# GpSimd makes six blocks of key parts later: none in the matrix memory layer, two in the expert rounds, four between the units of the causal layer

## The diff under test

The two blocks of the matrix memory layer move behind it, the four blocks there shift by two, so that blocks 6 to 9 are made between it and the experts. Blocks 10 and 11 are made in the expert rounds. Blocks 12 to 15 are made in halves in the causal layer, after GpSimd's own work of units 8 to 15: the first two steps in an even unit, the last two and the store in the next. SyncE loads expert 9 and the keys of units 0 and 1 later, and waits for the stored blocks at units 16 and 19 of the causal layer rather than ahead of it. The counts that others wait for follow.

```diff
-    LOADED = (80, 80, 48, 96, 96, 64)
+    LOADED = (80, 80, 32, 96, 96, 48)
...
-    UP_LOADED = {2: ("l0_in", 48), 3: ("block_in0", 160), 4: ("block_in1", 160), 5: ("w0_in", 96), 6: ("block_in1", 224), 7: ("w0_in", 144)}
-    DOWN_LOADED = {4: 128, 5: 192, 6: 256, 7: 304}
+    UP_LOADED = {2: ("l0_in", 64), 3: ("block_in0", 160), 4: ("block_in1", 160), 5: ("w0_in", 96), 6: ("block_in1", 224), 7: ("w0_in", 144)}
+    DOWN_LOADED = {4: 112, 5: 176, 6: 240, 7: 288}
...
         self.load(sp, dram, 8, "block_in2")
+        early.store(sp, 10)
+        sp.wait_ge(s("l0_proj"), 5)
+        sp.dma_start(k.moe.ap, moe).then_inc(s("w0_in"), 16)
+
+    def late_sync(self, sp, dram, early, causal):
+        s = self.k.s
         for slot in range(2):
             sp.wait_ge(s(f"split_out{slot}"), 64)
         sp.wait_ge(s("early_product"), 2 * 8)
-        self.load(sp, dram, 9, "block_in2")
-        for u in range(2):
-            causal.load_keys(sp, u)
-        early.store(sp, 10)
-        sp.wait_ge(s("l0_proj"), 5)
-        sp.dma_start(k.moe.ap, moe).then_inc(s("w0_in"), 16)
-
-    def late_sync(self, sp, dram, early):
-        s = self.k.s
+        self.load(sp, dram, 9, "l0_in")
         sp.wait_ge(s("block_y"), 4)
         self.load(sp, dram, 10, "l0_in")
         early.stored(sp, early.LATE)
         self.load(sp, dram, 11, "l0_in")
         self.load(sp, dram, 12, "block_in0")
+        for u in range(2):
+            causal.load_keys(sp, u)
         sp.wait_ge(s("block_y"), 5)
         self.load(sp, dram, 13, "block_in0")
...
-    BEFORE_MLSTM, BEFORE_MLP, BEFORE_EXPERTS = 6, 8, 12
+    BEFORE_MLP, BEFORE_EXPERTS, BEFORE_CAUSAL = 6, 10, 12
...
+    def half(self, pool, o, n, second):
+        k, (i, b, c), part = self.k, self.BLOCKS[n], self.parts[n % 2]
+        key = k.kt[:, i * 512 + (b * DC + c) * M:][:, 0:512]
+        if second:
+            o.step(pool.tensor_copy(part[:, 1], self.rest))
+            o.step(pool.tensor_tensor(part[:, 2], self.rest, part[:, 1], ALU.subtract))
+            self.store(pool, n)
+        else:
+            pool.wait_ge(k.s(f"split_out{n % 2}"), 16 * (n // 2))
+            o.step(pool.tensor_copy(part[:, 0], key))
+            o.step(pool.tensor_tensor(self.rest, key, part[:, 0], ALU.subtract))
...
             if t == 8:
                 pool.sem_inc(s("queries"), 1)
+            if 8 <= t < 16:
+                split.half(pool, o, split.BEFORE_CAUSAL + (t - 8) // 2, t % 2)
...
         found_sync()
-        for slot in range(2):
-            sp.wait_ge(k.s(f"split_out{slot}"), 8 * len(Split.BLOCKS))
         sp.wait_ge(k.s("l0_proj"), 6 + ROUNDS)
         for u in range(2, 32):
             if u >= 4:
                 sp.wait_ge(*self.at("keys_queries", 2 * (u - 3)))
+            if u in (16, 19):
+                for slot in range(2):
+                    sp.wait_ge(k.s(f"split_out{slot}"), (96, 128)[u == 19])
             self.load_keys(sp, u)
...
-            split.gpsimd(pool, o, 0, split.BEFORE_MLSTM)
+            split.gpsimd(pool, o, 0, split.BEFORE_MLP)
             Norm.gpsimd(k, pool, o, 1)
             Mlstm.gpsimd(k, pool, o, 0, 1)
-            pool.wait_ge(s("l0_hin"), 1)
-            split.gpsimd(pool, o, split.BEFORE_MLSTM, split.BEFORE_MLP)
             Mlstm.gpsimd(k, pool, o, 1, 3)
             split.gpsimd(pool, o, split.BEFORE_MLP, split.BEFORE_EXPERTS)
             Norm.gpsimd(k, pool, o, 2)
             pool.wait_ge(s("block_up"), 7)
-            split.gpsimd(pool, o, split.BEFORE_EXPERTS, len(split.BLOCKS))
-            n1.gpsimd(pool, o)
+            split.gpsimd(pool, o, split.BEFORE_EXPERTS, split.BEFORE_CAUSAL)
+            n1.gpsimd(pool, o, split)
```

More of the change, by code:

```diff
@@ L558, in load_found_down @@
         if t >= 5:
-            sp.wait_ge(self.k.s("block_in2"), 64 + 64 * (t - 4))
+            sp.wait_ge(self.k.s("block_in2"), 48 + 64 * (t - 4))
         self.load_found(sp, dram, t, 1024, 512, "block_in2")
@@ L577, in groups, with early_sync @@
         return range(3 if t == ROUNDS - 1 else 4)
-    UP_LOADED = {2: ("l0_in", 48), 3: ("block_in0", 160), 4: ("block_in1", 160), 5: ("w0_in", 96), 6: ("block_in1", 224), 7: ("w0_in", 144)}
-    DOWN_LOADED = {4: 128, 5: 192, 6: 256, 7: 304}
-    def early_sync(self, sp, dram, moe, early, causal):
+    UP_LOADED = {2: ("l0_in", 64), 3: ("block_in0", 160), 4: ("block_in1", 160), 5: ("w0_in", 96), 6: ("block_in1", 224), 7: ("w0_in", 144)}
+    DOWN_LOADED = {4: 112, 5: 176, 6: 240, 7: 288}
+    def early_sync(self, sp, dram, moe, early):
         k, s = self.k, self.k.s
@@ L1690, in gpsimd, with store @@
             o.step(pool.tensor_tensor(part[:, 2], self.rest, part[:, 1], ALU.subtract))
-            pool.dma_start(self.scratch[b * DC + c].rearrange("a p m -> p a m")[:, :, i * 512:i * 512 + 512], part).then_inc(s(f"split_out{n % 2}"), 16)
+            self.store(pool, n)
+    def store(self, pool, n):
+        i, b, c = self.BLOCKS[n]
+        pool.dma_start(self.scratch[b * DC + c].rearrange("a p m -> p a m")[:, :, i * 512:i * 512 + 512],
+                       self.parts[n % 2]).then_inc(self.k.s(f"split_out{n % 2}"), 16)
+    def half(self, pool, o, n, second):
[4 more added lines that the diff above has]
+            o.step(pool.tensor_tensor(part[:, 2], self.rest, part[:, 1], ALU.subtract))
+            self.store(pool, n)
+        else:
+            pool.wait_ge(k.s(f"split_out{n % 2}"), 16 * (n // 2))
+            o.step(pool.tensor_copy(part[:, 0], key))
+            o.step(pool.tensor_tensor(self.rest, key, part[:, 0], ALU.subtract))
 class Keys:
@@ L1801, in steps_of_second, with gpsimd @@
             yield lambda: self.spread(pool.tensor_copy, 1, parts, i)
-    def gpsimd(self, pool, o):
+    def gpsimd(self, pool, o, split):
         k, s = self.k, self.s
@@ L3155, in _ @@
                 gated.load(sp, dram["blocks"], n)
-            experts.early_sync(sp, dram["experts"], dram["moe"], early, n1)
+            experts.early_sync(sp, dram["experts"], dram["moe"], early)
             sp.wait_ge(s("block_y"), 1)
@@ L3162, in _ @@
                 gated.load(sp, dram["blocks"], n)
-            experts.late_sync(sp, dram["experts"], early)
+            experts.late_sync(sp, dram["experts"], early, n1)
             def parts(to, source, n, loaded):
```

## What the kernel has to compute

```python
x = x + _L0_xattn_ref(_layernorm(x), ctx_2048, mask_BxS2_bk0)
x = x + _L0_attn_ref(_layernorm(x), ...)     # matrix memory layer, then a gated MLP
x = x + _L0_ffn_ref(_layernorm(x), ...)      # router, top 2 of 16 experts, one shared expert
x = x + _L1_xattn_ref(_layernorm(x), ctx_2048, ctx_2048)   # the causal layer
...
def _mha(q, k, v):                           # causal layer: 16 heads of 16, 2048 keys
    qh = q.reshape(B, Sq, HEADS, hd).transpose(0, 2, 1, 3)
    kh = k.reshape(B, Sk, HEADS, hd).transpose(0, 2, 1, 3)
    vh = v.reshape(B, Sk, HEADS, hd).transpose(0, 2, 1, 3)
    scores = jnp.einsum('bhqd,bhkd->bhqk', qh, kh) / math.sqrt(hd)
    causal = ki <= qi                        # qi starts at Sk - Sq
    scores = jnp.where(causal[None, None], scores, MASKED_BIAS)
    attn = jax.nn.softmax(scores, axis=-1)
    return jnp.einsum('bhqk,bhkd->bhqd', attn, vh)
```

## Baseline

| what | value |
|---|---|
| median of 3 runs | 1087.01 us (1085.42 to 1088.35) |
| profiled execution, its own time | 1087.82 us |
| its span in the trace | 1086.0 us |
| PE, DVE, ACT, POOL busy in the span | 1008.1, 703.9, 501.2, 238.6 us |
| share of the chain that ended last: PE, DVE, DMA, POOL | 76%, 12%, 3%, 1% |
| means of GpSimd's four steps of a block (L1687 to L1690) | 610, 1175, 783, 1248 ns |
| mean of issuing its store (L1691) | 806 ns |
| expert rounds | about 164 to 221 us |
| causal layer | about 227 to 352 us |
| DMA share and rate, 176 to 192 us | 1.02 to 1.03, 407 to 421 GB/s |
| DMA share and rate, 148 to 164 us | 0.44 to 0.54, 151 to 222 GB/s |
| blocks 12 to 15 made by GpSimd | 165.8 to 187.8 us |

### Its profile

The page is one execution under the profiler, slowest core; times in us unless marked ns, Lnnn a source line. Parts: engine busy times, 40 slices in busy tenths (PEclk is TensorE's granted clock), DMA queues, the critical chain, the costliest instruction groups (busy, mean ns, idle before and its releaser), DMA issues.

```text
span 1086.0 us, 23469 instructions
## 1 busy us (share of the span) xinstructions
PE 1008.1 (93%) x9600; PEld 800.5 (74%) x9600; DVE 703.9 (65%) x1352; ACT 501.2 (46%) x889; POOL 238.6 (22%) x361
## 2 busy tenths in 40 slices
PE   8999898788999889999989899999999999999886
PEld 3755674446677547777765789999999999999764
DVE  3746355376886478888545776776666576777466
ACT  3242222245776358888764533433323223332384
POOL 4630527012132000000012511210010133332120
PEclk9999998999999999999999999999999999999997
DMA  9761869667663426000141000131111122100000
GB/s 381 299 235 71 307 241 352 223 195 207 184 160 99 162 79 209 2 2 2 41 155 40 1 1 21 40 117 40 41 58 39 57 63 68 59 21 11 1 2 11
DMA packets 42202, 116.66 MB, mean 107 GB/s; under 512 B 4592, under 2 KB 13296, under 8 KB 40432
## 3 DMA queue, kind: packets, MB, share of 16 engines
q1 hardware_dynamic: 38192, 103.56, 28.4%
q0 software_dynamic: 2752, 9.44, 2.5%
q10 hardware_dynamic: 1152, 2.16, 0.5%
HBM read 99.94 MB, written 15.20 MB: 106 GB/s over the span
## 4 chain that ended last, share of the span: by engine, by line
PE 76%; DVE 12%; issue 4%; ACT 3%; DMA 3%; SPq 1%; POOL 1%; DVEq 0%; ACTq 0%; POOLq 0%
PE ps L2588 11%; PE ps L2545 10%; PE ps L1734 6%; PE ps L2102 6%; PE ps L2443 4%; PE ps L2432 4%; PE ps L440 3%; PE ps L2093 3%; PE ps L1890 3%; PE ps L1901 3%; PE ps L433 3%; PE ps L1397 2%; DMA arena<-experts_in 2%; PE ps L1389 2%; PE ps L1742 1%
## 5 line engine op out<-in xcount | busy, mean ns | idle before, releaser
L2588 PE MATMUL ps<-arena 128*128 128x129 f32 x1024 | 126.6, 276 | 1.7 <-DVE xn L2775 1.7
L2588 PEld LDWEIGHTS ps<-arena 128*128 128x128 f32 x1024 | 119.6, 191 | 2.5 <-ACT arena L2694 2.1
L2028 DVE TENSOR_REDUCE st<-ps 128x1 f32<-128x512 f32 x128 | 82.4, 686 | 22.9 <-PE ps L1890 21.1
L2727 DVE TENSOR_REDUCE probT<-ps 128x128 f32<-128x1024 f32 x64 | 82.6, 1290 | 21.9 <-PE ps L2545 12.8
L2205 DVE CUSTOM_DVE_ANT_0 arena<-ps,arena 128x1024 f32<-128x1024 f32 x64 | 75.8, 1223 | 21.7 <-PE ps L2093 18.4
L2694 ACT ACTIVATE arena<-arena 128x1024 f32<-128x1024 f32 x64 | 71.1, 1111 | 27.4 <-DVE arena L2739 27.4
L2667 ACT COPY w<-ps 128x128 f32<-128x128 f32 x32 | 8.5, 266 | 160.0 <-PE ps L2554 160.0
L1975 ACT ACTIVATE arena<-ps 128x1024 f32<-128x1024 f32 x64 | 65.8, 1030 | 32.8 <-PE ps L1901 31.8
L2739 DVE TENSOR_TENSOR arena<-ps,probT 128x1024 f32<-128x1024 f32 x64 | 79.6, 1286 | 1.1
L2102 PEld LDWEIGHTS ps<-const,arena 128*128 128x128 f32 x512 | 54.8, 141 | 31.5 <-issue 24.3
L170 POOL TENSOR_SCALAR small<-small 128x4 f32<-128x4 f32 (+1 forms) x44 | 13.3, 303 | 285.8 <-DVE small L2482 152.8
(11 more groups left out here) (511 smaller groups left out, 2016.8 us busy)
## 6 DMA issues: line engine op xcount, KB each, us to landing
arena<-ctxT_in SPq DMA_DIRECT2D x28, 512.0 KB, 4.1
arena<-experts_in SPq DMA_DIRECT2D x16, 768.0 KB, 6.1
arena<-experts_in SPq DMA_DIRECT2D x15, 512.0 KB, 8.8
key_parts<-w POOLq DMA_DIRECT2D x16, 384.0 KB, 6.6
arena<-key_parts SPq DMA_DIRECT2D x32, 192.0 KB, 3.4
arena<-blocks_in SPq DMA_DIRECT2D x6, 768.0 KB, 19.8
arena<-ctx_in SPq DMA_DIRECT2D x2, 2176.0 KB, 25.3
arena<-early_values SPq DMA_DIRECT2D x4, 1088.0 KB, 11.9
```

Of the source, the lines that this page charges most:

```text
L2028: dve.tensor_reduce(self.mx[:, u % 2, n:n + 1], k.ps[:, n % 2, :], AX.X, ALU.max).then_inc(s("reduced"), 1)
L2588: last = pe.matmul(k.ps[:, 7, 0:DH + 1], self.prob(u)[:, ch * P:ch * P + P], v, start=(ch == 0), stop=(ch == MC))
L2727: dve.tensor_reduce(self.largest[:, h * P:(h + 1) * P], bank.rearrange("p (c t) -> p t c", t=P), AX.X, ALU.max).then_inc(s("c3_max"), 1)
```

## Expected

It took TensorE's waits for transfers in the expert rounds and for unit 19's keys, with a slowed clock, as decisive. Terms -1.5 + 3.7 + 1.5 = +3.7 us gave 1090.7 us, with 1085 to 1095.5 us for 8 in 10.

## On the chip

New time over old: 1.0053, so slower.

The changed kernel takes 1089.47 us (median of 20 runs), the kernel before 1083.09 us (20 runs, those of before's table among them). The ratio is 1.0053, with a 95% interval of 1.0037 to 1.0069: slower by about 6 us. The profiled execution of the changed kernel took 1092.84 us and its span is 1091.0 us, 5.0 us over the span of before.

What follows compares the result with a forecast made beforehand.

Steps and rivals of the forecast that it cites:

- Expert rounds: Expert rounds: two of four 384 KB block writes taken out, about 1.9 us less transfer ahead of later expert loads; credited 1.5 us.
- Matrix memory layer and moved loads: Two blocks taken out beside TensorE's chain, and expert 9 and first keys moved to half idle queues at 142-165 us: nothing.
- The stall at unit 19: Causal layer: SyncE waits for the last block's store before unit 19's keys, so TensorE stands for 3 to 4 us.
- the rival case: Last write lands in some 4 us, stall under 1.5 us, expert rounds give 1.9 us or more: 1085.5 us; chance of faster 0.22.
- The clock behind the stall: Causal layer, after unit 19's stall: the clock falls again, costing some 1.5 us more by the slowed projection.
- GpSimd's lateness from its blocks in units 8 to 15: Causal layer: block halves make GpSimd up to 0.9 us late, hidden by the 1.3 us between shift and turn.

## Looking back

### Why the prediction was right, and where it was not

The forecast was +3.7 us, 1090.7 us with a range to 1095.5 us and slower as the likeliest side; +6.4 us was measured. The direction and the place were right. That 1090.7 us lies close to the measured 1089.5 us is luck: the forecast started from 1087.0 us, the median of three runs, which 20 runs put at 1083.1 us, and its difference was 2.7 us too small. The main cause of the outcome is the one named: **SyncE waits for the last block's store ahead of the loads of unit 19's keys, which do not need that block.** The keys that need it are those of units 24 to 31, and the weight load that overwrites its buffers follows the loads of unit 19. With this wait moved behind those loads and nothing else changed the kernel took 1083.5 us instead of 1089.5 us, the time of the kernel before; with it one unit earlier the stall came one unit earlier, 3.98 us at unit 18 and none at unit 19.

Point by point:

- **Expert rounds, forecast -1.5 us.** Two stores fewer were to let the later expert loads land earlier. Right in kind, small by half: the rounds took 50.5 us instead of 53.3 us, and in two further kernels with the two stores fewer 50.7 and 51.0 us. With GpSimd's blocks back where they were and the new order of loads kept they took 53.1 us. TensorE's three waits for expert weights became 0.5 to 0.7 us shorter, 1.9 us in all. Its waits for them sum to 9.4, 9.5 and 10.0 us in the three kernels with two blocks fewer there, against 11.3 us before and 11.8 us with GpSimd's blocks back. The remaining 0.9 us were not taken apart; one part is the group of products behind the first wait's projection, which took 1.04 us at full clock instead of 1.93 us.
- **Matrix memory layer and moved loads, forecast nothing.** Right for the layer: TensorE needed 60.51 us there against 60.52 us. For the moved loads it is right within the noise: the kernel with GpSimd as before and the moved loads took 0.9997 of the time of the kernel before (0.9974 to 1.0020). The MLP, from whose start these loads were moved away, took 1.8 to 2.0 us longer in three of four traces with the new order, through a low clock, and whether that is of the change stays open.
- **The stall at unit 19, forecast 3 to 4 us.** The step was that SyncE waits for the last block's store ahead of unit 19's keys, so that TensorE gets them late. It held, and the stall was 2.98 us. Two errors in the sizes cancelled in part: the store landed 4.6 us after its issue began and not 6.6 us, the median over all 16 stores of the kernel before; the key loads took 5.8 us from their issue to TensorE's use of them and not 4.6 us. So the rival case, a store landed in some 4 us, came near for the store but not for the stall, which it put under 1.5 us. The Trainium skill, in "DMA: Bandwidth & Descriptors", section "Anatomy of one DMA — SWDGE (gpsimd) path", gives 2.0 us plus the bytes at 436 GB/s for a transfer issued by GpSimd. For 384 KB that makes an estimate of 2.9 us. The trace with the wait one unit earlier, 3.1 us at a DMA share of 0.29, agrees with it; the 4.6 us of the changed kernel, at 0.77, are above it.
- **The clock behind the stall, forecast 1.5 us.** This is the term that was mis-sized most. Units 17 to 20 took 18.16 us instead of 10.90 us, 7.3 us more, of which the stall is 2.98 us. So about 4.3 us are the price of work at the granted clock of 0.50 (1.2 GHz), which lasted until 308 us. The forecast took one slowed projection of the expert rounds (3.64 us instead of 1.92 us) for the whole price. The Trainium skill, in "TensorE: Matmul & The Clock Gate", section "HAM oscillation — how this bites in real kernels", warns that idle stretches behind a DMA wait make TensorE begin cold; this case's trace agrees, with 0.50 behind the stall and 1.00 ahead of it.
- **GpSimd's lateness from its blocks in units 8 to 15, forecast as hidden.** This step failed. GpSimd makes a shift from each row maximum, and TensorE turns (transposes) it for its next products. The forecast took 1.3 us between shift and turn. Unit 16 of the kernel before has that, from 291.73 to 292.99 us, and units 10 and 14 leave over 1.4 us once the shift is ready. In the other units of 8 to 15 the turn followed within 0.2 us. The kernel before, timeline of all engines at unit 12:

```profile
277.81 0.19 POOL L1821 TENSOR_TENSOR probT<-st,probT 128x1 bf16<-128x1 f32 x1
278.14 0.22 PE L1879 MATMUL ps<-ident,probT 128*99 128x128 bf16 x1
```

The same unit after:

```profile
272.70 0.16 DVE L2059 TENSOR_REDUCE st<-st 128x1 f32<-128x5 f32 x1
272.96 0.86 POOL L1695 DMA_DIRECT2D key_parts<-w  x1 [0.30 <-POOL w L1703]
...
273.82 0.20 POOL L1837 CAST probT<-st 128x1 bf16<-128x1 f32 x1
274.11 0.19 POOL L1838 TENSOR_TENSOR probT<-st,probT 128x1 bf16<-128x1 f32 x1
...
274.35 0.26 PE L1899 MATMUL ps<-ident,probT 128*99 128x128 bf16 x1 [0.74 <-POOL probT L1838]
```

  Before, the turn began 0.14 us after the shift was ready. After, the maximum was there at 272.86 us, but GpSimd was still issuing a store until 273.82 us, and TensorE stood 0.74 us. GpSimd was as late in unit 16, where no such wait followed. All three kernels that make blocks in the causal layer have one wait of 0.74 us in their traces, the two others have none. Units 8 to 17 took 33.2 to 33.7 us with the blocks between them and 32.0 and 32.7 us without, about 1.1 us more by the means (33.48 and 32.35 us). Only 0.74 us of it is seen as a wait for GpSimd. The short waits without a releaser make 1.92 us in the changed kernel, 1.44 us in the kernel before and 2.11 us with GpSimd as before, so they are not tied to the blocks.

What adds up: -2.8 us in the expert rounds, +7.3 us at unit 19, +1.5 us in units 8 to 17, which makes +6.0 us. The rest of the 9.5 us of the causal layer, +1.0 us behind unit 20 and -0.3 us ahead of unit 8, is not the blocks': 20 to 31 took 40.16 us in the kernel with GpSimd as before, and 0 to 8 took between 30.7 and 35.5 us in kernels that do the same there.

What stays open is how far the slow store (4.6 against 3.1 us) and the slow key loads (5.8 against 4.6 us) come from each other; no run took them apart. It also stays open why the clock was low for so much longer behind the one stall than behind the other, and whether the new order of loads costs the 1.0 us behind unit 20.

### What to carry to other kernels

A queue that issues in one fixed order turns a wait for one buffer into a wait for everything behind it, so put each wait directly ahead of the first transfer that needs it: moving this one past three loads gave 6 us back. A stall of 3 to 4 us in TensorE's chain cost 1.4 and 2.4 times its length in the two traces that have one, because the clock was low afterwards; price it with the whole stretch until the clock is back, not with one instruction. And before filling an engine's idle time, look in every unit at how soon its next result is used: GpSimd idled 2 to 4 us per unit, but in unit 12 its result was used 0.14 us after it was ready, so the filling must end before the next input comes.

### What the runs showed that was not expected

The price of the low clock did not follow the length of the stall in the two traces that have one: behind 2.98 us TensorE worked for 9.3 us at a granted clock of 0.50, which cost 4.3 us; behind 3.98 us, with the wait one unit earlier, it did so for 4.7 us, which cost 1.6 us. The medians of the two kernels, 1089.5 and 1087.8 us, are too close for their noise to confirm it. Identical programs also differed by 1.9 us in the MLP (27.14 and 29.01 us) and by 4.8 us in units 0 to 8 of the causal layer (30.71 and 35.48 us), so a difference of two single traces in one stretch is worth little until a third trace has it too.
